# Mixture-of-experts stages with output matmuls in column halves, weights copied ahead, and more gather and scatter buffers

## What was changed

The output matmuls of both blocks are split into two of 64 stationary columns each, which write partitions 0 to 63 and 64 to 127 of the result. In the second block ScalarE copies the 384 columns of the expert's output weights into one of two fixed buffers ahead of the block, and the matmuls read them there. The order on TensorE goes from hidden half 0, outputs half 0, hidden half 1, outputs half 1 to both hidden halves and then both output halves. ScalarE's loop is unrolled. Gather buffers go from 4 to 8, output buffers from 4 to 12, and gathers run 7 ahead rather than 6.

```diff
+NXG, NYS, AHEAD = 8, 12, 7
-        xg = [at(28 * K + 512 * n, 256, F16) for n in range(4)]
+        xg = [at(56 * K + 512 * n, 256, F16) for n in range(NXG)]
+        w2s = [at(40 * K + 1536 * n, HALF) for n in range(2)]
-        ys = [at(43 * K + 256 * n, C) for n in range(4)]
+        ys = [at(60 * K + 256 * n, C) for n in range(NYS)]
...
-                        mm = pe.matmul(o[:, e * C:(e + 1) * C], g32[it % 4][:, jt * P:(jt + 1) * P],
-                                       W2g[:, e * C:(e + 1) * C], start=False, stop=(e == 7))
+                        for q in (0, 64):
+                            mm = pe.matmul(o[q:q + 64, e * C:(e + 1) * C], g32[it % 4][:, jt * P + q:jt * P + q + 64],
+                                           W2g[:, e * C:(e + 1) * C], start=False, stop=(e == 7))
...
                 def outputs(b, half):
                     pe.wait_ge(gg_rdy, 2 * b + half + 1)
-                    if half == 0 and b >= 2:
-                        pe.wait_ge(ys_rdy, b - 1)
+                    if half == 0:
+                        pe.wait_ge(w2s_rdy, b + 1)
+                        if b >= 2:
+                            pe.wait_ge(ys_rdy, b - 1)
                     n, o = 2 * (b % 2) + half, bank(6 + b % 2)
                     for c in range(3):
-                        wt = W2[:, bass.ds(expert[b], 1), 3 * half + c, :].rearrange("p a n -> p (a n)")
-                        mm = pe.matmul(o[:, 0:C], f32[n][:, c * P:(c + 1) * P], wt, start=(half == 0 and c == 0),
-                                       stop=(half == 1 and c == 2))
+                        wt = w2s[b % 2][:, (3 * half + c) * C:(3 * half + c + 1) * C]
+                        for q in (0, 64):
+                            mm = pe.matmul(o[q:q + 64, 0:C], f32[n][:, c * P + q:c * P + q + 64], wt,
+                                           start=(half == 0 and c == 0), stop=(half == 1 and c == 2))
...
                     for half in range(2):
                         if b < NBLK:
                             hidden(b, half)
+                    for half in range(2):
                         if b:
                             outputs(b - 1, half)
...
+                def select(b):
+                    if b % 8 == 0:
+                        word[0] = act.value_load(word_i[:, b // 8:b // 8 + 1], min_val=0, max_val=8 ** 8 - 1)
+                    e = word[0] // 8 ** (b % 8) % 8
+                    act.copy(w2s[b % 2], W2[:, bass.ds(e, 1), :, :].rearrange("p a c n -> p (a c n)")).then_inc(w2s_rdy, 1)
...
+                for b in range(NBLK):
                     for half in range(2):
...
                         act.activation(s32[half], bank(half)[:, 0:HALF], ACT.Silu).then_inc(s_rdy, 1)
+                        if half == 0 and b < 2:
+                            select(b)
+                    if b >= 2:
+                        outputs(b - 2)
+                        select(b)
...
             def gather(b):
-                if b >= 4:
-                    pool.wait_ge(tp_rdy, b - 3)
+                if b >= NXG:
+                    pool.wait_ge(tp_rdy, b - NXG + 1)
...
-            for b in range(6):
+            for b in range(AHEAD):
                 gather(b)
             for b in range(NBLK):
-                if b + 6 < NBLK:
-                    gather(b + 6)
+                if b + AHEAD < NBLK:
+                    gather(b + AHEAD)
                 pool.wait_ge(ys_rdy, b + 1)
```

More of the change, by code:

```diff
@@ L237, in build @@
             "t_ready", "yt_ready", "e_ready")]
-        s_rdy = sem("silu_ready")
+        s_rdy, w2s_rdy = sem("silu_ready"), sem("w2_selected")
         hh_rdy, gg_rdy, yy_used, ys_rdy = [sem(n) for n in ("hh_ready", "gg_ready", "yy_used", "ys_ready")]
-        ld_rt, st_rows, gathered = sem("ld_routing"), sem("st_rows"), [sem(f"gathered{n}") for n in range(4)]
-        scattered = [sem(f"scattered{n}") for n in range(4)]
+        ld_rt, st_rows, gathered = sem("ld_routing"), sem("st_rows"), [sem(f"gathered{n}") for n in range(NXG)]
+        scattered = [sem(f"scattered{n}") for n in range(NYS)]
         row2_rdy, sums_ld, y_sum, sum_rdy = sem("scatter_rows_ready"), [sem("sums_ld0"), sem("sums_ld1")], sem("y_sum"), sem("sum_ready")
@@ L392, in _ @@
                          xrow.rearrange("p j s n -> p j (s n)")).then_inc(st_rows, 16)
-            for n in range(4):
-                sp.wait_ge(scattered[n], 16 * ((NBLK + 3 - n) // 4))
+            for n in range(NYS):
+                sp.wait_ge(scattered[n], 16 * ((NBLK + NYS - 1 - n) // NYS))
             for h in range(2):
@@ L720, in ffn1 @@
                 pe.wait_ge(exp_rdy, 1)
-                pe.wait_ge(ld_w2, 16)
                 pe.wait_ge(st_done, 16)
@@ L728, in transposes @@
                 def transposes(b):
-                    pe.wait_ge(gathered[b % 4], 16 * (b // 4 + 1))
+                    pe.wait_ge(gathered[b % NXG], 16 * (b // NXG + 1))
                     if b >= 2:
@@ L733, in transposes @@
                     for s in range(2):
-                        mm = pe.transpose(dst[:, s * P:(s + 1) * P], xg[b % 4][:, s * P:(s + 1) * P], ident[:])
+                        mm = pe.transpose(dst[:, s * P:(s + 1) * P], xg[b % NXG][:, s * P:(s + 1) * P], ident[:])
                     mm.then_inc(tp_rdy, 1)
@@ L945, in ffn1 @@
                 gates()
-                def outputs(b, u4, turn):
-                    act.wait_ge(yy_used, 2 * b + 2)
[L950 to L955, removed]
+                word = [0]
+                def select(b):
[3 more added lines that the diff above has]
+                    act.copy(w2s[b % 2], W2[:, bass.ds(e, 1), :, :].rearrange("p a c n -> p (a c n)")).then_inc(w2s_rdy, 1)
@@ new lines, in outputs @@
+                def outputs(b):
+                    act.wait_ge(yy_used, 2 * b + 2)
+                    if b >= NYS:
+                        act.wait_ge(scattered[b % NYS], 16 * (b // NYS))
+                    act.mul(ys[b % NYS], bank(6 + b % 2)[:, 0:C], gate[:, b:b + 1]).then_inc(ys_rdy, 1)
+                act.activation(scratch[:], scratch[:], ACT.Silu)
+                act.wait_ge(exp_rdy, 1)
+                act.wait_ge(ld_w2, 16)
+                act.wait_ge(gate_rdy, 1)
+                for b in range(NBLK):
@@ L956, in step @@
                     for half in range(2):
                         act.wait_ge(hh_rdy, 2 * b + half + 1)
-                        if not (isinstance(b, int) and b == 0):
+                        if b:
                             act.wait_ge(gg_rdy, 2 * b + half - 1)
                         act.activation(s32[half], bank(half)[:, 0:HALF], ACT.Silu).then_inc(s_rdy, 1)
-                    if not (isinstance(b, int) and b < 2):
-                        outputs(b - 2, (u4 + 2) % 4, turn if u4 >= 2 else turn - 1)
@@ L974, in ffn1 @@
+                    if b >= 2:
+                        outputs(b - 2)
+                        select(b)
                 for b in (NBLK - 2, NBLK - 1):
-                    outputs(b, b % 4, b // 4)
+                    outputs(b)
             ffn0()
@@ L1046, in gather @@
             def gather(b):
-                if b >= 4:
-                    pool.wait_ge(tp_rdy, b - 3)
-                pool.indirect_dma_start(xg[b % 4], None, rows_x, bass.IndirectOffsetOnAxis(ap=row_i[:, b:b + 1], axis=0)
-                                        ).then_inc(gathered[b % 4], 16)
-            for b in range(6):
+                if b >= NXG:
+                    pool.wait_ge(tp_rdy, b - NXG + 1)
+                pool.indirect_dma_start(xg[b % NXG], None, rows_x, bass.IndirectOffsetOnAxis(ap=row_i[:, b:b + 1], axis=0)
+                                        ).then_inc(gathered[b % NXG], 16)
+            for b in range(AHEAD):
                 gather(b)
             for b in range(NBLK):
-                if b + 6 < NBLK:
-                    gather(b + 6)
+                if b + AHEAD < NBLK:
+                    gather(b + AHEAD)
                 pool.wait_ge(ys_rdy, b + 1)
@@ L1060, in _ @@
                 pool.indirect_dma_start(shares, bass.IndirectOffsetOnAxis(ap=row2_i[:, b:b + 1], axis=0),
-                                        ys[b % 4], None).then_inc(scattered[b % 4], 16)
+                                        ys[b % NYS], None).then_inc(scattered[b % NYS], 16)
         @block.vector
```

## The computation

```python
# first block: all 8 experts for every token, H = 128, in float32
def step(acc, params):
    w1, bb1, w2, bb2, we = params
    h = gelu(xf @ w1 + bb1)
    y = h @ w2 + bb2
    return acc + we[:, None] * y
...
# second block: the best 2 of 8 experts for each token, H = 682
h1 = einsum('nc,ehc->neh', flat, w1)
h3 = einsum('nc,ehc->neh', flat, w3)
h = silu(h1) * h3
y = einsum('neh,ech->nec', h, w2)
out = einsum('ne,nec->nc', gates, y)
```

## Baseline

| what | value |
|---|---|
| the profiled execution's own time; its span | 468.37 us; 466.5 us |
| busy over the span: TensorE, VectorE, ScalarE, GpSimd | 345.5, 286.9, 216.0, 150.3 us |
| 360 to 390 us (second block): TensorE, VectorE, ScalarE, GpSimd busy; granted clock | 29.73, 13.82, 11.87, 19.95 us; 1.00 |
| 333 to 345 us (its beginning): TensorE busy; granted clock | 8.20 us; 0.60 |
| 196 to 207 us (first block): TensorE, VectorE, ScalarE, GpSimd busy; granted clock | 11.00, 6.33, 8.20, 6.68 us; 1.00 |
| 79 to 81 us and 270 to 285 us: granted clock | 1.00; 0.97 |
| one silu (L960), one product (L1416), one gate multiplication (L953) | 0.49, 0.56, 0.31 us |
| one gather (L1049), one scatter (L1060), the pause between two of them | 0.981, 0.985, 0.30 us |

### Profiler output for the unedited kernel

How to read it: one execution, slowest core, us unless ns; L and a number is a source line. 1 busy time by engine, 2 the same in 40 slices (tenths; PEclk the granted TensorE clock), 3 DMA queues, 4 the chain that set the end, 5 groups by cost and what they waited for, 6 DMA issues and landing times.

```text
span 466.5 us, 13981 instructions
## 1 busy us (share of the span) xinstructions
PE 345.5 (74%) x5643; PEld 293.7 (63%) x5643; DVE 286.9 (62%) x647; ACT 216.0 (46%) x402; POOL 150.3 (32%) x124
## 2 busy tenths in 40 slices
PE   0469879979979835999906488411599999999980
PEld 0238767558866433888805477211399999999980
DVE  6898958679865747466797512899244444444432
ACT  3747764676834526677616422340033434343430
POOL 8200000210000120465694000030346666666540
PEclk9969989989989975799955689655589999999995
DMA  5000000000064942355100015020011111111104
GB/s 180 1 1 4 4 1 3 1 3 4 4 236 196 348 150 90 77 157 141 35 0 1 2 24 233 0 90 1 17 29 37 34 36 36 35 37 35 37 14 139
DMA packets 10304, 28.83 MB, mean 62 GB/s; under 512 B 3156, under 2 KB 3798, under 8 KB 8840
## 3 DMA queue, kind: packets, MB, share of 16 engines
q1 hardware_dynamic: 7752, 24.15, 15.1%
q0 software_dynamic: 2496, 3.84, 2.7%
HBM read 25.13 MB, written 2.92 MB: 60 GB/s over the span
## 4 chain that ended last, share of the span: by engine, by line
PE 50%; DVE 12%; issue 3%; ACT 2%; DMA 2%; POOL 1%; SPq 0%; POOLq 0%; DVEq 0%; ACTq 0%
PE ps L749 12%; PE ps L760 11%; PE ps L609 5%; PE ps L594 3%; PE ps L660 2%; PE ps L421 2%; PE ps L673 2%; PE ps L528 2%; DVE arena L1106 2%; PE ps L717 1%; DVE stats L1076 1%; ACT arena L930 1%; PE ps L734 1%; DMA arena<-shares 1%; PE ps L576 1%
## 5 line engine op out<-in xcount | busy, mean ns | idle before, releaser
L960 ACT ACTIVATE arena<-ps 128x384 f32<-128x384 f32 x78 | 38.3, 491 | 97.0 <-PE ps L749 97.0
L1416 DVE TENSOR_TENSOR arena<-ps,arena 128x384 f32<-128x384 f32 x78 | 43.5, 558 | 63.2 <-ACT arena L960 51.0
L749 PE MATMUL ps<-arena 128*128 128x128 f16 x936 | 67.1, 223 | 1.0 <-issue 0.9
L760 PE MATMUL ps<-arena 128*128 x468 | 66.4, 279 | 0.3 <-ACT arena L953 0.3
L749 PEld LDWEIGHTS ps<-arena 128*128 x936 | 59.1, 102 | 2.4 <-issue 1.9
L760 PEld LDWEIGHTS ps<-arena 128*128 128x128 f32 x468 | 58.7, 193 | 1.8 <-issue 0.8
L1011 POOL TENSOR_TENSOR arena<-arena 128x512 f16<-128x512 f32 x8 | 9.3, 1157 | 135.2 <-ACT arena L885 135.2
L1049 POOL DMA_INDIRECT arena<-rows_x,arena x39 | 38.2, 981 | 35.9 <-DVE arena L1390 24.3
L1060 POOL DMA_INDIRECT shares<-arena x39 | 38.4, 985 | 34.2 <-ACT arena L953 33.6
L421 PE MATMUL ps<-ident,arena 128*128 128x128 f32 x64 | 16.2, 430 | 42.6 <-DVE arena L1106 42.6
L421 PEld LDWEIGHTS ps<-ident,arena 128*128 128x128 f32 x64 | 12.0, 220 | 45.9 <-DVE arena L1106 32.0
(11 more groups left out here) (215 smaller groups left out, 826.6 us busy)
## 6 DMA issues: line engine op xcount, KB each, us to landing
arena<-in_wc SPq DMA_DIRECT2D x8, 1024.0 KB, 10.5
arena<-in_w SPq DMA_DIRECT2D x16, 384.0 KB, 3.2
arena<-in_w SPq DMA_DIRECT2D x1, 1536.0 KB, 6.5
arena<-in_numbers SPq DMA_DIRECT2D x1, 1024.0 KB, 8.4
rows_x<-arena SPq DMA_DIRECT2D x1, 1024.0 KB, 3.9
arena<-shares SPq DMA_DIRECT2D x4, 256.0 KB, 3.6
arena<-in_wprep SPq DMA_DIRECT2D x1, 640.0 KB, 4.7
arena<-rows_x,arena POOLq DMA_INDIRECT x39, 2.6
```

Of the source, the lines that this page charges most:

```text
L749: mm = pe.matmul(bank(2 * w + half)[:, c * P:(c + 1) * P], wt.rearrange("p a n -> p (a n)"), xb[b % 2][:, i * P:(i + 1) * P], start=(i == ...
L760: mm = pe.matmul(o[:, 0:C], f32[n][:, c * P:(c + 1) * P], wt, start=(half == 0 and c == 0), stop=(half == 1 and c == 2))
L960: act.activation(s32[half], bank(half)[:, 0:HALF], ACT.Silu).then_inc(s_rdy, 1)
L1416: dve.tensor_tensor(f32[2 * odd + half], bank(2 + half)[:, 0:HALF], s32[half], ALU.mult).then_inc(gg_rdy, 1)
```

## Timing with the edit

New time over old: 0.9723, so faster.

The changed kernel takes 456.33 us (median of 9 runs, 455.08 to 459.44), the kernel before 469.57 us (10 runs on the same chips); the ratio is 0.9723, 95% interval 0.9699 to 0.9747. That is 13.2 us less, where 26 were forecast.

The account below looks back on a forecast made before the run. TensorE bounded both stages before; after the change GpSimd was to bound the second block and ScalarE the first. Minus 19 us and minus 7 us, together about 26, gave 444 us, range 438 to 452.

Parts of the forecast that it names:

- the step of 0.03 us of a long run of 64-column tiles: Output matmuls of both blocks: entries in alternating 64-column halves step at 0.03 us, as 32 entries elsewhere took 1.15 us.
- the two halves of a tile overlap: Second block's outputs: 24 entries in alternating halves fall from 1.35 to about 0.75 us a block.
- The forecast's way to a slower time, no overlap: Both blocks' outputs: entries step at 0.06 us, 0.09 and 0.12 us more than before, ending at about 477 us; slower 0.04.
- TensorE needs 2.25 us a block in the second block: Second block: with outputs at about 0.75 us, TensorE needs about 2.25 us a block, below GpSimd's 2.57.
- GpSimd becomes the bound at 2.57 us a block: Second block: a gather and a scatter with their pauses, 2 times 1.285 us, bound each block at 2.57 us.
- the forecast 88.7: Second block: first scatter at about 346.5 us, 69 GpSimd steps behind it, last scatter at about 435, not 454.52 us.
- 19 us: Second block: the last scatter comes earlier and the tail behind it stays, minus 19 us.
- the first block gives 7 us, with ScalarE as the bound at 1.03 us a pair: First block: a pair falls from 1.27 us to ScalarE's bound of about 1.03; 0.24 times 32, minus 7 us.
- a block took 2.8 us before: Second block, kernel before: TensorE's hidden and output entries with the transposes take 2.8 us for each of 39 blocks.

## Afterwards

### Why the forecast of 444 us missed the measured 456.33

Below, an "entry" is one of the two parts in which the profile shows a float32 matmul, and a "step" the time from the start of one entry to the next. A "pair" is one token group with one expert in the first block; a "block" in "us a block" is one of the 39 row blocks of the second.

**The main cause.** The prediction took the step of 0.03 us of a long run of 64-column tiles, and put it into loops in which such tiles alternate with 128-column ones. Each change of size costs TensorE about 0.1 us, as the next weights are no longer loaded under the running matmul. With every matmul of the first block split into halves, so that sizes never change there, the kernel took 450.50 instead of 456.33 us, and the outputs of a pair 0.47 instead of 0.62 us. The stage took 39.9 instead of 49.3 us, a part of which is the clock, which rose 3.8 us sooner in that trace.

**That the two halves of a tile overlap: right, and it is the main part of the gain.** Twenty-four half-tile entries take 0.85 us in the second block, where 12 whole ones took 1.34. With the second block's outputs whole again the kernel took 465.85 us, so the halves there are worth 8.2 of the 13.2 us (by the ratios of the times). The forecast's way to a slower time, no overlap, did not happen.

**That TensorE needs 2.25 us a block in the second block: too small.** The forecast's own terms (2.8 less 1.35, plus 0.75) make 2.2. It came out at 2.577 us. A pair of size changes costs 0.23 us of it, as the kernel with hidden and output halves in turn shows, which has two such pairs in a block (2.65 us a block, 462.88 us in one run). Another 0.15 us come with register instructions for the weights' addresses: the hidden matmuls stall once the output entries between them are short, although nothing in them was changed. That TensorE's queue cannot deliver them in time is the likely reason, not a shown one. With every second gather left out and the hidden weights at a fixed address a block took 2.418 us and the kernel 450.25 us; with every second gather left out alone, 2.569 and 455.48 us.

**That GpSimd becomes the bound at 2.57 us a block: wrong, though the number fits, which is luck.** With every second gather left out GpSimd needs 1.93 us a block, and a block took 2.569 us, against 2.577 with all gathers in place. The equal numbers hid the error until the last gather was out. For the seven steps between the last eight scatters the forecast had 1.285 us each; five came at 2.35 to 2.62 us, TensorE's pace, and only the last two at 1.27. That is 6 us more. From the first scatter to the last it was 95.3 us instead of the forecast 88.7, and the second block gave 13.3 instead of 19 us.

**That the first block gives 7 us, with ScalarE as the bound at 1.03 us a pair: not there.** The 1.03 us had no row behind it; ScalarE's busy time gives 0.95. A plain pair fell from 1.27 to 1.15 us, with the two changes of size in it, and TensorE stayed the bound (it is busy without a gap from 188 to 230 us). Each pair that opens a group of eight alternates bias matmuls of 128 columns with output halves, changes size eight times, and took 0.76 us more at the full clock. The stage took 49.3 us, against 49.1 before. With the first block's outputs whole again the kernel took 458.79 us, so the halves there are worth 0 to 3 us, and that remains unsettled: the low granted clock at the stage's beginning ended 2.8 us apart in the traces of those two kernels.

**That a block took 2.8 us before: slightly wrong.** It was read from one block. Over 35 blocks it was 2.913 us: every eighth, in which TensorE's queue loads new expert numbers, took 3.5, and the others 2.84 on average. Copied output weights, the order and the buffers together removed these pauses: with whole outputs in the second block and the rest of the change kept, a block took 2.792 us and the kernel 4.8 us less than before. The forecast gave them nothing. So the halves in the second block brought 8.2 of the 13.2 us, and the rest of the change about the other five, the first block's 0 to 3 among them. Which of the copied weights, the order and the buffers did it was not separated.

What was slow to begin with are the whole float32 tiles: 128x128 float32 tiles step at 0.11 us an entry, while float16 tiles of that size with 64 moving columns step at 0.03 us (around 81 us in the trace of before). The Trainium skill's page "TensorE: Matmul & The Clock Gate", section "Weight-path perf modes — Fast Weight Load (FWL) and DoubleRow", says that the faster way of loading is there for full 128-column tiles that are not float32. The trace agrees in that the float32 tiles have the longer step; no run here changed the type of the outputs. The gain of the halves is another matter: float32 tiles of 64 columns step at 0.06 us where they all write the same half (7.33 us for 122 entries in the trace of before), and at 0.03 only where they alternate.

### What to carry to other kernels

A step measured in a long run of one tile size holds only for long runs. Count the changes of size in the loop and price each at 0.1 us, or put the whole loop at one size: the hidden matmuls in halves cost nothing here (0.43 us either way), and made the outputs' gain real. When a matmul gets several times faster, the matmuls behind it with addresses from registers can stall (0.15 us a block here); the likely reason is that the slow ones gave the queue its time. Where two engines need the same time a block, look at a stretch in which one of them is relieved (here behind the last gather) before naming the bound. Read a block's time over at least one full period of the loop: every eighth block was about 0.65 us longer in the kernel before and 0.4 in the changed one.

### What the hardware showed that was not expected

- A change between 128-column and 64-column stationary tiles costs about 0.1 us (0.09 to 0.14 us in three loops), and the first weight load behind it starts together with its own matmul; between tiles of one size, in the first block before, it started 0.21 us ahead.
- Two 512-column matmuls of 128 stationary columns and four of 64 in alternating halves both take 0.43 us.
- Twelve register instructions among 24 matmuls with a step of 0.056 us came with 0.15 us a block once the matmuls between such runs took 0.035 us an entry (0.85 us for 24); the 50 entries a block with fixed addresses ran without a pause but for 0.1 us in every eighth block. With 0.11 us an entry between them, the same twelve cost nothing (2.79 us in every block).
- The two costs overlap: four changes of size a block instead of two cost 0.12 us more (2.698 against 2.577), not 0.23. That the queue catches up in the pauses is a reading; no run shows it by itself.
